# Turning the last four weights inside the last stage, and dividing its first block by head group on VectorE

## The chip, the cores and the metric

The kernel runs on one core of one Trainium2 chip. The metric is the device time of one execution in microseconds (us). Engines are called TensorE (PE in the rows), VectorE (DVE), ScalarE (ACT), GpSimd (POOL) and SyncE (SP, which here issues every DMA). A granted clock of 1.00 is TensorE at 2.4 GHz, 0.50 is 1.2 GHz.

## The reference, cut to what matters

```python
def xattn(q_in, mem, mask, Wq, Wk, Wv, Wo):          # 16 heads of 32
    q, k, v = split(q_in @ Wq.T), split(mem @ Wk.T), split(mem @ Wv.T)
    attn = softmax(where(mask, q @ k.T / sqrt(32), -inf))
    return merge(attn @ v) @ Wo.T
def ffn(x, W_r, W_k, W_v, mu_r, mu_k):
    x_prev = x shifted by one token, zeros first
    xr, xk = mu_r * x + (1 - mu_r) * x_prev, mu_k * x + (1 - mu_k) * x_prev
    return sigmoid(xr @ W_r.T) * (relu(xk @ W_k.T) ** 2 @ W_v.T)
x = x + xattn(layernorm(x), ctx, mask, Wq, Wk, Wv, Wo)   # x: 8 x 1024 x 512, f32
x = x + ffn(layernorm(x), W_r, W_k, W_v, mu_r, mu_k)     # weights: 512 x 512, f32
```

## The kernel before, in words

Every product is split: each f32 operand becomes a high half (a rounded copy, made by ScalarE) and a low half (the value less the high half, made by VectorE or GpSimd), and `products` (L36) multiplies low by high, high by low and high by high, 12 matmuls of 128x512 for one output bank.

The program is a row of blocks, each with one instruction stream per engine, and all engines meet at a barrier between two blocks: `prepare_weights` for the first three weights, `project` (q, k and v to DRAM), `attend` (scores, softmax numerators and sums; it leaves the undivided output in the DRAM tensor `attended` and the reciprocals of the sums in `inverse_rows`), then `prepare_weights` again for Wo, W_r, W_k, W_v (the block that the change takes out), and `finish`.

`prepare_weights`, for each of 16 quarter weights n: TensorE turns four 128x128 squares into a PSUM bank (L103), ScalarE copies the bank as the high half (L113), VectorE subtracts it for the low half (L121), and turn n + 4 waits for low half n. Two of the four weights are loaded ("early") during `attend` into `o_nat`; the block's SyncE stream loads the other two into `k_nat`.

`finish` works over 16 blocks of 512 tokens, n = 0 to 15 (batch i, half j). For one block: SyncE loads the attended block into `c_a_in` (1 MB, L791) and the reciprocals, each row broadcast to 32 partitions, into `c_a_half` (four DMAs, 1 MB, L796). GpSimd multiplies the two, "the division" (L843, whole block, 128x2048). ScalarE makes the high half (L908), GpSimd the low half (L847). TensorE multiplies by Wo in four groups of 12 matmuls (`attention_out`, into `c_v`), VectorE adds each to x (L972, `residual`), then computes the statistics of the layernorm (L975, L980, L983), GpSimd raises to the power -0.5 (L849), VectorE normalises (L986), TensorE turns the result (L872), and `mix` makes xk and xr with their halves (L998, L1003, ScalarE L919, L1008). Then TensorE computes the key product (`c_a<-c_xk,ork_w`), ScalarE takes the relu (L931), VectorE squares (L1032), and so on; at the end VectorE multiplies and adds (L1054, L1057) and SyncE stores.

Block 0 has all of this in a row, since nothing else is there to do. From then on a loop over n runs, in which TensorE's order is: key product of n, `attention_out` of n + 1, gate product of n, turn of n + 1, value product of n.

The order inside a block is the order of the code; semaphores hold it together. SyncE's stream in `finish` begins: the two `c_mu` loads (L818, 512 elements of 4 bytes each), `c_a_in` and `c_a_half` of block 0, `c_x` of blocks 0 and 1, then, once `c_a_half` of block 0 is split, `c_a_in` of block 1, and, once `attention_out(0)` is done, `c_a_half` of block 1.

Of the kernel before, what the change touches and what calls it, by code (L numbers as in the profile page):

```python
# [6 lines left out]
F32 = mybir.dt.float32  # L7
# [707 lines left out]
def finish(nc, x, attended, inverse, mu, wo, wr, wk, wv, ident, spare, out):  # L715


    with ExitStack() as ctx:
# [12 lines left out]
        mixed = [sb(f"mixed{c}", [P, BLK]) for c in range(C)]  # L731
        xk = [sb(f"xk{s}", [P, C, BLK], F32R) for s in range(2)]
        xr = [sb(f"xr{s}", [P, C, BLK], F32R) for s in range(2)]
        act_sq = [sb(f"act_sq{o}", [P, BLK]) for o in range(C)]
        kact = [sb(f"kact{s}", [P, C, BLK], F32R) for s in range(2)]
        gate, final = spare
# [9 lines left out]
        v_bank = [ctx.enter_context(nc.psum_tensor(f"c_v{k}", [P, BLK], F32)) for k in range(4)]  # L746
        mu_loaded = sem("mu_loaded")
# [37 lines left out]

        @block.sync
        def _(sp):
# [13 lines left out]
            def stage(i, j, after):  # L803
                n = NB * i + j
                if after:
                    sp.wait_ge(a_high, n + 2)
                    sp.wait_ge(a_low, n + 2)
# [8 lines left out]

            for k in range(2):
# [18 lines left out]
        def _(pool):  # L836
# [8 lines left out]
            def low_and_power(n):  # L845
                pool.wait_ge(a_high, n + 1)
                nc.gpsimd.tensor_tensor(a_half[1][:], a_in[:], a_half[0][:].bitcast(F32), ALU.subtract).then_inc(a_low, 1)  # L847
                pool.wait_ge(variance_made, n + 1)
# [6 lines left out]
            low_and_power(NB * B - 1)  # L855

        @block.tensor
        def _(pe):
            def attention_out(n, before):

                pe.wait_ge(a_low, n + 1)
# [33 lines left out]

            attention_out(0, 0)
            turn(0)
            with pe.Fori(0, NB * B - 1) as n:
# [4 lines left out]
        def _(act):  # L903
            def a_split(n, first=False):
                act.wait_ge(a_divided, n + 1)
                if not first:
                    act.wait_ge(o_done, n * TT)
# [8 lines left out]
            def mix_split(n, k):  # L916
                for c in range(C):
                    act.wait_ge(mix_made, n * (2 * C) + (k * C + c + 1))
                    nc.scalar.activation((xk, xr)[k][0][:, c, :], mixed[c][:], ACT.Copy).then_inc(mix_high, 1)  # L919
# [208 lines left out]
```

## Time and profile before

| | |
|---|---|
| time, median of 3 runs | 3184.07 us (3182.38 to 3185.74) |
| the profiled execution's own time | 3186.76 us |
| its span in the trace | 3185.0 us |
| what lies around the span | 1.76 us |
| mean granted clock of TensorE | 0.977 |
| TensorE busy with matmuls | 3055.9 us, 96% of the span |

The span is from the first to the last instruction. Busy shares are means over stages with different limits, so a stage is read by its own rows: when an engine starts, and what ended the wait before it. Times in rows are counted from the start of the span.

### The profile page before, as it was taken

To read this page: it belongs to the slowest core of one execution; us is meant where nothing else is said; L and a number is where in the kernel's file an instruction comes from. 1 tells how busy PE (TensorE), PEld (TensorE's weight loads), DVE (VectorE), ACT (ScalarE), POOL (GpSimd) and SP (SyncE) were. 2 spreads that over 40 slices of the span, in tenths; PEclk is the share of its full clock that TensorE was granted. 3 is DMA by queue.
4 is the path that set the end of the run, shared out by engine and by line. 5 is a ranking of instruction groups with operands and counts; after the bars stand their busy time and mean duration, and the time that the engine had idled before them with its cause. 6 is when DMAs were issued, how large, how long until landed. Compare 5 with 4: busy or idle time off the path is not lost. (4 is left out here: it accounts for less than half of the span.)

```text
span 3185.0 us, 46801 instructions
## 1 busy us (share of the span) xinstructions
PE 3055.9 (96%) x16048; PEld 2006.3 (63%) x16048; DVE 2160.8 (68%) x3793; ACT 1553.2 (49%) x2891; POOL 1780.6 (56%) x1355
## 2 busy tenths in 40 slices
PE   6999999789999999999999999999966999999998
PEld 5888888645555555555555555555524888888887
DVE  4554445277777777777777777777724777777775
ACT  2222222136666666666666666666642433443342
POOL 0000000049999999999999999999952222222120
PEclk8999999979999999999999999999987999999999
DMA  4655555353232323232323232333112133223221
GB/s 177 209 204 202 209 186 197 138 129 95 68 95 68 95 68 95 69 95 69 98 74 96 74 93 77 86 83 81 48 58 81 61 99 105 77 81 105 92 66 53
DMA packets 209966, 331.14 MB, mean 104 GB/s; under 512 B 40064, under 2 KB 74952, under 8 KB 209800
## 3 DMA queue, kind: packets, MB, share of 16 engines
q1 hardware_dynamic: 209800, 329.06, 34.5%
q8 instruction: 88, 1.44, 0.2%
q14 instruction: 78, 0.64, 0.1%
HBM read 209.20 MB, written 118.10 MB: 103 GB/s over the span
## 5 line engine op out<-in xcount | busy, mean ns | idle before, releaser
L682 DVE TENSOR_REDUCE b_part_max<-b_m 128x1 f32<-128x512 f32 x2048 | 1260.0, 679 | 408.4 <-PE b_m L597 408.3
L639 POOL TENSOR_TENSOR b_acc<-b_acc,b_prob 128x512 f32<-128x512 f32 x1024 | 1274.6, 1300 | 0.0
L668 ACT ACTIVATE b_prob<-b_score 128x512 f32<-128x512 f32 x2048 | 1039.2, 623 | 300.3 <-PE b_score L558 182.8
L558 PE MATMUL b_score<-b_q_stack,b_k_stack 99*128 99x512 f32 x2048 | 843.4, 417 | 14.2 <-DMA b_q_stack<-b_max_half 13.1
L597 PE MATMUL b_m<-b_k_stack,b_q_stack 97*128 97x512 f32 x2048 | 816.9, 408 | 23.4 <-DMA b_k_stack<-mask_rows 22.9
L558 PEld LDWEIGHTS b_score<-b_q_stack,b_k_stack 99*128 99x128 f32 x2048 | 385.6, 189 | 368.4 <-issue 211.8
L570 PE MATMUL b_out<-b_prob,b_v_in 128*32 128x512 f32 x4096 | 493.9, 600 | 1.0 <-ACT b_prob L668 1.0
L597 PEld LDWEIGHTS b_m<-b_k_stack,b_q_stack 97*128 97x128 f32 x2048 | 392.9, 192 | 117.8 <-DVE b_part_max L682 47.3
L639 POOL TENSOR_TENSOR b_acc<-b_prob 128x512 f32<-128x512 f32 x256 | 320.6, 1285 | 134.7 <-ACT b_prob L668 134.7
L271 POOL TENSOR_TENSOR a_rstd<-a_variance,a_power 128x4 f32<-128x4 f32 x16 | 16.2, 1011 | 520.9 <-DVE a_variance L321 520.9
L570 PEld LDWEIGHTS b_out<-b_prob,b_v_in 128*32 128x32 f32 x4096 | 107.0, 109 | 238.2 <-issue 175.1
L847 POOL TENSOR_TENSOR c_a_half<-c_a_in,c_a_half 128x2048 fp32r<-128x2048 f32 x16 | 78.1, 4880 | 254.2 <-ACT c_a_half L908 254.2
L36 PE MATMUL c_v<-ork_w,c_a_half 128*128 128x512 f32 x768 | 179.7, 393 | 25.6 <-POOL c_a_half L847 25.6
L36 PE MATMUL c_a<-c_xk,ork_w 128*128 128x512 f32 x768 | 185.4, 400 | 10.0 <-DVE c_xk L1008 7.7
L36 PE MATMUL a_p<-a_xT,qkv_w 128*128 128x512 f32 x768 | 184.3, 396 | 0.0
L36 PE MATMUL c_v<-ork_w,c_kact 128*128 128x512 f32 x768 | 182.9, 397 | 0.0
L36 PE MATMUL a_p<-qkv_w,a_cT 128*128 128x512 f32 x768 | 182.7, 394 | 0.0
L36 PEld LDWEIGHTS c_v<-ork_w,c_a_half 128*128 128x128 f32 x768 | 145.7, 190 | 57.1 <-POOL c_a_half L847 25.8
L36 PE MATMUL c_a<-ork_w,c_xr 128*128 128x512 f32 x768 | 181.7, 395 | 0.0
L36 PE MATMUL a_p<-a_cT,qkv_w 128*128 128x512 f32 x768 | 176.7, 389 | 0.0
L36 PEld LDWEIGHTS c_a<-c_xk,ork_w 128*128 128x128 f32 x768 | 146.2, 191 | 46.6 <-issue 8.1
L849 POOL TENSOR_TENSOR c_rstd<-c_variance,c_power 128x4 f32<-128x4 f32 x16 | 16.1, 1008 | 274.2 <-DVE c_variance L983 274.2
(85 smaller groups left out, 2805.2 us busy)
## 6 DMA issues: line engine op xcount, KB each, us to landing
b_q_stack<-q_half SPq DMA_DIRECT2D x192, 256.0 KB, 4.5
b_k_stack<-k_half SPq DMA_DIRECT2D x384, 128.0 KB
q_half<-a_q_out SPq DMA_DIRECT2D x32, 1024.0 KB, 5.8
k_half<-a_k_out SPq DMA_DIRECT2D x32, 1024.0 KB, 5.4
a_x_in<-in_x_dram SPq DMA_DIRECT2D x16, 1024.0 KB, 7.6
a_c_in<-in_ctx_dram SPq DMA_DIRECT2D x16, 1024.0 KB, 5.5
v_rows<-a_v_out SPq DMA_DIRECT2D x64, 256.0 KB, 2.9
b_v_in<-v_rows SPq DMA_DIRECT2D x32, 512.0 KB, 6.9
```

Of the source, the lines that this page charges most:

```text
L36: last = nc.tensor.matmul(out, stat(s, c), mov(m, c), start=n == 0, stop=n == 3 * C - 1)
L271: nc.gpsimd.tensor_tensor(rstd[:], variance[:], power[:], ALU.pow).then_inc(rstd_made, 1)
L558: nc.tensor.matmul(score[place(n, u) % RING][:], k_stack[p][:, h, kc * P:(kc + 1) * P], q_stack[p][:, n % 2, h, :], start=True, stop=True) ...
L570: last = nc.tensor.matmul(out_bank[h * DH:(h + 1) * DH, :], v_in[p][:, kc, h * DH:(h + 1) * DH], prob[kc][:, h, :], tile_position=(0, h * DH),
L597: last = nc.tensor.matmul(bank[:], q_stack[p][0:STACK, t % 2, h, qt * P:(qt + 1) * P], k_stack[p][0:STACK, h, j * BLK:(j + 1) * BLK], star ...
L639: nc.gpsimd.tensor_tensor(total[:, h, :], prob[0][:, h, :] if kc == 1 else total[:, h, :], prob[kc][:, h, :], ALU.add).then_inc(pool_added, 1)
L668: nc.scalar.activation(prob[kc][:, h, :], score[place(n, u) % RING][:], ACT.Exp).then_inc(read_out, 1)
L682: nc.vector.tensor_reduce(part_max[t % 2][:, col, j:j + 1], bank[:], mybir.AxisListType.X, ALU.max).then_inc(m_free, 1)
L847: nc.gpsimd.tensor_tensor(a_half[1][:], a_in[:], a_half[0][:].bitcast(F32), ALU.subtract).then_inc(a_low, 1)
L849: nc.gpsimd.tensor_tensor(rstd[:], variance[:], power[:], ALU.pow).then_inc(rstd_made, 1)
```

## The change

The separate `prepare_weights` block for the last four weights is gone. Its work is now in `finish`, whose streams therefore begin right behind `attend`:

- Wo and W_k are now the weights loaded during `attend`. Their eight turns are the first work of TensorE in `finish` (into the `c_v` banks), with ScalarE (`weight_high`) and VectorE (`weight_low`) behind them, as before.
- W_r and W_v are loaded by `finish` into `c_act_sq` and `c_mixed`, which are made one tensor each for this. Their eight turns are put into `attention_out(0)`, two behind each of its four groups of products, into the two `c_a` banks. In VectorE's stream the two low halves stand behind the residual of the group.
- Block 0's division, high half and low half are done in four pieces by head group (128x512 each): VectorE divides and makes the low half, ScalarE the high half, one piece ahead of the other. GpSimd does neither for block 0 any more; for blocks 1 to 15 it does both as before.
- SyncE's stream in `finish` begins with `c_a_in` and `c_a_half` of block 0, then W_r, `c_x` of block 0, W_v, the two `c_mu`, `c_x` of block 1.

```diff
-            load_a(0, 0)
-            load_inverse(0, 0)
-            load_x(0, 0)
             load_x(0, 1)
-            sp.wait_ge(a_high, 1)
-            sp.wait_ge(a_low, 1)
+            sp.wait_ge(first_high, G)
+            sp.wait_ge(first_low, G)
             load_a(0, 1)
...
-            divide(0)
-            with pool.Fori(0, NB * B - 1) as n:
-                low_and_power(n)
+            raise_power(0)
+            divide(1)
+            with pool.Fori(1, NB * B - 1) as n:
+                low(n)
+                raise_power(n)
                 divide(n + 1)
...
+            def turn_weight(m, bank):
+                k, c = m // C, m % C
+                if c == 0:
+                    pe.wait_ge(w_loaded[k], 16)
+                for o in range(C):
+                    last = nc.tensor.transpose(bank[:, o * P:(o + 1) * P], w_in[k][:, o, c * P:(c + 1) * P], ident[:])
+                last.then_inc(w_turned, 1)
+
             def attention_out(n, before):
...
                 for tt in range(TT):
                     pe.wait_ge(v_free, n * (2 * TT) + (before + tt + 1))
                     products(nc, v_bank[tt][:], lambda s, c: a_half[s][:, c, tt * P:(tt + 1) * P],
                              lambda s, c: wo[s][:, c, :]).then_inc(o_done, 1)
+                    if isinstance(n, int) and n == 0:
+                        for m in later_turns(tt):
+                            if m >= 2 * C + 2:
+                                pe.wait_ge(w_low, m - 1)
+                            turn_weight(m, a_bank[m % 2])
...
+            for m in range(2 * C):
+                if m >= 4:
+                    pe.wait_ge(w_low, m - 3)
+                turn_weight(m, v_bank[m % 4])
+            pe.wait_ge(w_low, 2 * C)
             attention_out(0, 0)
             turn(0)
+            pe.wait_ge(w_low, 4 * C)
...
+            for m in range(2 * C):
+                weight_low(m)
+            dve.wait_ge(a_loaded, 16)
+            dve.wait_ge(inverse_loaded, 16 * HG)
+            for g in range(G + 1):
+                if g < G:
+                    nc.vector.tensor_tensor(a_in[:, g, :], a_in[:, g, :], a_half[1][:, g, :].bitcast(F32), ALU.mult
+                                            ).then_inc(first_divided, 1)
+                if g:
+                    dve.wait_ge(first_high, g)
+                    nc.vector.tensor_tensor(a_half[1][:, g - 1, :], a_in[:, g - 1, :], a_half[0][:, g - 1, :].bitcast(F32),
+                                            ALU.subtract).then_inc(first_low, 1)
             dve.wait_ge(mu_loaded, 32)
...
                     nc.vector.tensor_tensor(x1[j][:, tt, :], v_bank[tt][:], x1[j][:, tt, :], ALU.add).then_inc(v_free, 1)
+                    if isinstance(n, int) and n == 0:
+                        for m in later_turns(tt):
+                            weight_low(m)
...
-            with ExitStack() as space:
-                nat1, loaded1 = weight_space(nc, space, "k", len(later) - early)
-                prepare_weights(nc, "ork", later, nat + nat1, loaded + loaded1, w, ident, identity_made, early)
```

TensorE, from the end of `attend` to the end of the second group of `attention_out(0)`: before it had this (`ork_bank` are the banks of the block that goes, L373 is the end of `attend`).

```order
 L373 UNCONDITIONAL_BRANCH
-L93 UNCONDITIONAL_BRANCH
-L103 MATMUL ork_bank<-ident,o_nat 128x128 x32
-L103 MATMUL ork_bank<-ident,k_nat 128x128 x32
-L64 UNCONDITIONAL_BRANCH
-L857 UNCONDITIONAL_BRANCH
-L36 MATMUL c_v<-ork_w_0,c_a_half 128x512
```

Now, at the same place (L889 is a turn of a weight; the rows left out between L36 and the next L889 are the rest of the group of 12 products):

```order
+L882 UNCONDITIONAL_BRANCH
+L889 MATMUL c_v<-ident,o_nat 128x128 x32
+L36 MATMUL c_v<-c_w_0,c_a_half 128x512
...
+L889 MATMUL c_a<-ident,c_act_sq 128x128 x8
+L36 MATMUL c_v<-c_w_0,c_a_half 128x512
```

Half of the 64 turns stand ahead of the first product, and eight stand behind each of the four groups of products; the rows of the loop keep their order.

VectorE, the beginning of `finish`: before, the 16 low halves of weights (L121), then nothing of the division.

```order
-L121 TENSOR_TENSOR ork_w_1<-ork_bank,ork_w_0 128x512 x16
-L64 UNCONDITIONAL_BRANCH
-L952 UNCONDITIONAL_BRANCH
-L962 TENSOR_SCALAR c_rest<-c_mu 128x4 x2
-L963 MEMSET c_xT 128x4
-L972 TENSOR_TENSOR c_x_0<-c_v,c_x_0 128x512 x4
-L975 BN_STATS c_stats<-c_x_0 128x6 x4
```

Now (L1020 low half of a weight, L1029 division, L1033 its low half, L1047 residual):

```order
+L1020 TENSOR_TENSOR c_w_1<-c_v,c_w_0 128x512 x8
+L1029 TENSOR_TENSOR c_a_in<-c_a_in,c_a_half 128x512 x2
+L1033 TENSOR_TENSOR c_a_half<-c_a_in,c_a_half 128x512
...
+L1033 TENSOR_TENSOR c_a_half<-c_a_in,c_a_half 128x512 x2
+L1037 TENSOR_SCALAR c_rest<-c_mu 128x4 x2
+L1038 MEMSET c_xT 128x4
+L1047 TENSOR_TENSOR c_x_0<-c_v,c_x_0 128x512
...
+L1020 TENSOR_TENSOR c_w_1<-c_a,c_w_0 128x512 x2
+L1053 BN_STATS c_stats<-c_x_0 128x6 x4
```

Eight low halves of weights moved behind the residuals, the last two of them between the last residual and the statistics, and eight instructions of the division came in ahead of `c_rest`.

SyncE, the beginning of `finish`: before, behind the two loads of `k_nat` and a barrier, it issued:

```order
-L818 DMA c_mu<-in_L_ffn_mu_r_dram 128x4x1
-L818 DMA c_mu<-in_L_ffn_mu_k_dram 128x4x1
-L791 DMA c_a_in<-attended 128x4x512
-L796 DMA c_a_half<-inverse_rows 32x4x512 x4
-L800 DMA c_x_0<-in_x_dram 128x4x512
-L800 DMA c_x_1<-in_x_dram 128x4x512
```

Now, right behind `attend`:

```order
+L809 DMA c_a_in<-attended 128x4x512
+L814 DMA c_a_half<-inverse_rows 32x4x512 x4
+L837 DMA c_act_sq<-in_L_ffn_W_r_dram 128x4x512
+L818 DMA c_x_0<-in_x_dram 128x4x512
+L839 DMA c_mixed<-in_L_ffn_W_v_dram 128x4x512
+L841 DMA c_mu<-in_L_ffn_mu_r_dram 128x4x1
+L841 DMA c_mu<-in_L_ffn_mu_k_dram 128x4x1
+L818 DMA c_x_1<-in_x_dram 128x4x512
```

The two `c_mu` moved from ahead of the attended block to behind the second weight, and two weights of 1 MB stand in between.

## Rows read from the trace of the kernel before

**Rows 1.** The page's head and slices: busy tenths in 40 slices, granted clock.

```profile
span 3185.0 us, 46801 instructions
...
PE   6999999789999999999999999999966999999998
...
PEclk8999999979999999999999999999987999999999
```

**Rows 2.** Chain that ended last, 2380 to 2560 us: start, us, what.

```profile
2382.80 9.18 DMA c_a_half<-inverse_rows
...
2444.90 7.40 PE c_a L36 x24
2452.30 10.91 PE c_v L36 x48
2463.22 11.21 PE c_a L36 x48
```

**Rows 3.** Timeline, the block that goes: start, us, engine, what, [idle before <-releaser].

```profile
2365.07 0.34 SPq L500 DMA_DIRECT2D inverse_rows<-b_inverse  x1
...
2367.00 0.40 SPq L57 DMA_DIRECT2D k_nat<-in_L_ffn_W_k_dram  x1
...
2367.22 5.61 PE L103 MATMUL ork_bank<-ident,o_nat 128*128 128x128 f32 x32 [6.63 <-PEq L373]
...
2370.68 8.62 DVE L121 TENSOR_TENSOR ork_w<-ork_bank,ork_w 128x512 fp32r<-128x512 f32 x14 [0.16 <-ACT ork_w L113]
```

**Rows 4.** Timeline, `finish` up to the key product of block 0.

```profile
2379.57 0.37 SPq L818 DMA_DIRECT2D c_mu<-in_L_ffn_mu_r_dram  x1
...
2380.55 0.50 SPq L791 DMA_DIRECT2D c_a_in<-attended  x1
...
2392.15 4.49 POOL L843 TENSOR_TENSOR c_a_in<-c_a_in,c_a_half 128x2048 f32<-128x2048 f32 x1 [12.46 <-DMA c_a_half<-inverse_rows]
...
2403.21 13.45 PE L36 MATMUL c_v<-ork_w,c_a_half 128*128 128x512 f32 x48 [25.58 <-POOL c_a_half L847]
...
2408.62 0.69 DVE L972 TENSOR_TENSOR c_x<-c_v,c_x 128x512 f32<-128x512 f32 x1 [26.07 <-PE c_v L36]
...
2416.70 0.69 DVE L972 TENSOR_TENSOR c_x<-c_v,c_x 128x512 f32<-128x512 f32 x1 [2.03 <-PE c_v L36]
2417.31 2.46 DVE L975 BATCH_NORM_STATS2 c_stats<-c_x 128x6 f32<-128x512 f32 x4
...
2435.18 7.50 PE L36 MATMUL c_a<-c_xk,ork_w 128*128 128x512 f32 x24 [7.73 <-DVE c_xk L1008]
```

**Rows 5.** One-us windows: PE, PEld, DVE, ACT, POOL busy (x), PEclk, DMA share, GB/s.

```profile
2368.00:2369.00 1.00, 1.00 (x7) 1.00 (x6) 0.02 (x1) 0.60 (x1) 0.00 (x0) 0.50 0.66 156
...
2371.00:2372.00 1.00, 1.00 (x10) 0.82 (x8) 0.94 (x2) 1.00 (x3) 0.00 (x0) 1.00 1.01 391
...
2390.00:2391.00 1.00, 0.00 (x0) 0.00 (x0) 0.00 (x0) 0.00 (x0) 0.00 (x0) 0.50 1.08 223
...
2393.00:2394.00 1.00, 0.00 (x0) 0.00 (x0) 0.00 (x0) 0.00 (x0) 1.00 (x1) 0.50 1.06 389
```

**Rows 6.** The same columns over longer windows.

```profile
2403.00:2406.00 3.00, 2.79 (x7) 2.22 (x8) 0.00 (x0) 0.00 (x0) 0.15 (x1) 0.50 0.46 137
...
2409.00:2412.00 3.00, 3.00 (x15) 2.47 (x14) 1.00 (x2) 0.00 (x0) 0.00 (x0) 1.00 0.00 0
```

**Rows 7.** Timeline, single durations: pieces of 128x512, eight turns, VectorE beside GpSimd.

```profile
2429.70 0.63 ACT L919 ACTIVATE c_xk<-c_mixed 128x512 fp32r<-128x512 f32 x1 [1.62 <-DVE c_mixed L1003]
...
2433.57 1.47 DVE L1008 TENSOR_TENSOR c_xk<-c_mixed,c_xk 128x512 fp32r<-128x512 f32 x2
...
2474.25 1.04 PE L872 MATMUL c_t<-ident,c_xn 128*128 128x128 f32 x8
...
2491.74 6.91 DVE L1057 TENSOR_TENSOR o_nat<-o_nat,c_x 128x512 f32<-128x512 f32 x4
...
2492.00 4.90 POOL L847 TENSOR_TENSOR c_a_half<-c_a_in,c_a_half 128x2048 fp32r<-128x2048 f32 x1 [16.89 <-ACT c_a_half L908]
```

More of the change, by code:

```diff
@@ L712, in _, with finish @@
                 invert(n)
-def finish(nc, x, attended, inverse, mu, wo, wr, wk, wv, ident, spare, out):
+def finish(nc, x, attended, inverse, mu, weights, ident, nat, loaded, out):
     with ExitStack() as ctx:
@@ L730, in finish @@
         part = [sb(f"part{c}", [P, BLK]) for c in range(3)]
-        mixed = [sb(f"mixed{c}", [P, BLK]) for c in range(C)]
+        mixed = sb("mixed", [P, C, BLK])
         xk = [sb(f"xk{s}", [P, C, BLK], F32R) for s in range(2)]
         xr = [sb(f"xr{s}", [P, C, BLK], F32R) for s in range(2)]
-        act_sq = [sb(f"act_sq{o}", [P, BLK]) for o in range(C)]
+        act_sq = sb("act_sq", [P, C, BLK])
         kact = [sb(f"kact{s}", [P, C, BLK], F32R) for s in range(2)]
-        gate, final = spare
+        gate, final = nat
+        w = [[sb(f"w{k}_{s}", [P, C, D], F32R) for s in range(2)] for k in range(4)]
+        wo, wk, wr, wv = w
+        w_in = nat + [act_sq, mixed]
         mus = [sb(f"mu{k}", [P, C]) for k in range(2)]
@@ L746, in finish @@
         v_bank = [ctx.enter_context(nc.psum_tensor(f"c_v{k}", [P, BLK], F32)) for k in range(4)]
+        w_loaded = loaded + [sem(f"w_loaded{k}") for k in range(2)]
+        w_turned = sem("w_turned")
+        w_high = sem("w_high")
+        w_low = sem("w_low")
+        first_divided = sem("first_divided")
+        first_high = sem("first_high")
+        first_low = sem("first_low")
         mu_loaded = sem("mu_loaded")
@@ L784, in finish, with weight_bank, later_turns @@
         block = ctx.enter_context(nc.Block())
+        def weight_bank(m):
+            return v_bank[m % 4] if m < 2 * C else a_bank[m % 2]
+        def later_turns(tt):
+            return range(2 * C + 2 * tt, 2 * C + 2 * tt + 2)
         @block.sync
@@ L903, in _, with weight_high, a_split @@
         def _(act):
[L904 to L907, printed above, removed]
+            def weight_high(m):
+                act.wait_ge(w_turned, m + 1)
+                nc.scalar.activation(w[m // C][0][:, m % C, :], weight_bank(m)[:], ACT.Copy).then_inc(w_high, 1)
+            def a_split(n):
+                act.wait_ge(a_divided, n)
+                act.wait_ge(o_done, n * TT)
                 nc.scalar.activation(a_half[0][:], a_in[:], ACT.Copy).then_inc(a_high, 1)
@@ L942, in stage @@
                     mix_split(n + 1, 1)
-            a_split(0, first=True)
+            for m in range(2 * C):
+                weight_high(m)
+            for g in range(G):
+                act.wait_ge(first_divided, g + 1)
+                nc.scalar.activation(a_half[0][:, g, :], a_in[:, g, :], ACT.Copy).then_inc(first_high, 1)
+            for m in range(2 * C, 4 * C):
+                weight_high(m)
             turned_copy(0)
@@ L959, in _, with weight_low @@
             dve.sem_inc(stored, 16)
+            def weight_low(m):
+                dve.wait_ge(w_high, m + 1)
+                nc.vector.tensor_tensor(w[m // C][1][:, m % C, :], weight_bank(m)[:], w[m // C][0][:, m % C, :].bitcast(F32),
+                                        ALU.subtract).then_inc(w_low, 1)
+            for m in range(2 * C):
+                weight_low(m)
[9 more added lines that the diff above has]
+                                            ALU.subtract).then_inc(first_low, 1)
             dve.wait_ge(mu_loaded, 32)
@@ L1089, in block_program @@
         with ExitStack() as scope:
-            later = [wo, wr, wkf, wvf]
-            early = len(later) // 2
+            later = [wo, wkf, wr, wvf]
+            early = 2
             nat, loaded = weight_space(nc, scope, "o", early)
@@ L1096, in block_program @@
                    attended.ap(), later[:early], nat, loaded)
-            w = [[scope.enter_context(nc.sbuf_tensor(f"ork_w{k}_{s}", [P, C, D], F32R)) for s in range(2)]
-                 for k in range(len(later))]
-            with ExitStack() as space:
-                nat1, loaded1 = weight_space(nc, space, "k", len(later) - early)
-                prepare_weights(nc, "ork", later, nat + nat1, loaded + loaded1, w, ident, identity_made, early)
             finish(nc, x, attended.ap().rearrange("(b g) p t -> b g p t", g=G),
-                   inverse_rows.ap().rearrange("(b g j) h t -> b j h g t", g=G, j=NB), (mu_r, mu_k), w[0], w[1], w[2], w[3],
-                   ident, nat, out)
+                   inverse_rows.ap().rearrange("(b g j) h t -> b j h g t", g=G, j=NB), (mu_r, mu_k), later, ident, nat, loaded,
+                   out)
 _INS = ['x', 'ctx_1024', 'mask_Bx1x1xS2_bf1', 'L0_xattn_Wq', 'L0_xattn_Wk', 'L0_xattn_Wv', 'L0_xattn_Wo',
```

36 lines of the change are left out of this document (23 added, 13 removed).

## The prediction

> **What bounds the kernel now.** I read the page's head and slices first [rows 1]. TensorE is busy 96% of the span; what is to be seen is that the tenths drop to 6 in two slices, 2309 to 2468 us (a slice is 79.6 us), and that the granted clock dips there too. So there is one place in the later half where TensorE stands, and it is where `attend` ends and `finish` begins. The chain of waits says what rules on either side of it [rows 2]: before the loop it goes through a DMA, behind 2444.90 us it is TensorE alone, in pieces of 48 products in 10.91 to 11.21 us with nothing between. In the loop, then, an edit on another engine is worth nothing; what is gained or lost ahead of the first key product goes straight to the end. The time to predict is therefore the start of that key product: 2435.18 us now [rows 4].
>
> The timelines show how it comes about. `attend`'s last DMA is issued at 2365.07, the next block starts at 2367.00, and VectorE makes its last low half at 2370.68 + 8.62 = 2379.30 [rows 3]. Only at 2380.55 is block 0's attended output asked for; the division starts at 2392.15, `attention_out(0)` at 2403.21; it ends at about 2416.66 (13.45 us), and 18.52 us of residual, statistics, turn and mix later the key product starts [rows 4].
>
> **Term 1: the loads start earlier.** The first load of `finish` will be issued where the first load of the removed block is now, 2367.00 [rows 3], not 2380.55 [rows 4]: 13.55 us. It lands as long after its issue as now if nothing changes in the queue. Now that is 11.43 us: from 2380.55 to 2382.80 + 9.18 = 2391.98 [rows 2]. Two things change. The small `c_mu` packets no longer stand ahead; their 1024 elements hold the DMA engines at the start. And behind the reciprocals there are 4 MB (W_r, `c_x`, W_v, `c_x`) and not 2. The windows tell whether what stands behind delays what stands ahead: at 2390 us, with both `c_x` loads long issued, the DMA engines move 223 GB/s, and at 2393, when the reciprocals have landed, 389 GB/s, the rate of the weights at 2371 [rows 5]. The low rate belongs to the broadcast rows and the `c_x` loads come after it, so the queue works in order and the longer tail costs nothing. For the `c_mu` packets I take 0.2 us of gain, bounds 0 and 0.6 us (their two issues take 0.98 us of SyncE, 2379.57 to 2380.55 [rows 4], which the 13.55 us hold already). Landing: 2367.00 + 11.23 = 2378.2 us. Term 1: 13.75 us. VectorE is ready by then: 8 low halves at the pace of 8.62 / 14 = 0.62 us from about 2369 end at 2374.
>
> **Term 2: the division.** Now it is 2403.21 - 2392.15 = 11.06 us: three whole-block instructions one behind the other [rows 4]. New: eight VectorE instructions of 128x512 and four of ScalarE. The nearest rows are the low halves of `mix`, same shape, both inputs in SBUF: 1.47 us for two with a ScalarE copy of 0.63 us between [rows 7], and the pace of 0.62 us of the weights [rows 3]. Written out from the first division: division 0 at 0, division 1 at 0.6, low half 0 at 1.4 (0.69 + 0.63 of ScalarE and the hand-overs), then one each 0.6: division 2, low half 1, division 3 at 3.2, low half 2; high half 3 from 3.9 to 4.5, low half 3 from 4.56 to 5.25. With the hand-over to TensorE 5.3 us. GpSimd must be idle for this to hold: four VectorE instructions took 6.91 us while GpSimd made a low half of 4.90 us [rows 7], where 2.5 would do. It is, since its first instruction for block 0 is the power. If that cover were gone the term would lose 4.4 us. Bounds: 4.9 us (all eight at 0.61) and 6.5. Term 2: 11.06 - 5.3 = 5.75 us. `attention_out(0)` starts at 2378.2 + 0.15 + 5.3 = 2383.7 us, 19.5 us earlier.
>
> **Term 3: turns between the groups.** 24 of the 32 late turns of squares (eight behind each of the first three groups) lie ahead of the last product. Eight turns at the full clock take 1.04 us [rows 7], with the change of operand 1.1: 3 x 1.1 = 3.3 us. Each waits for low half m - 2's bank; between two pairs lie 2.7 us of products, and the pair of low halves needs about 2.5 us after the group (below), so this wait is close but covered. W_r lands 2.7 us behind the reciprocals at 389 GB/s, about 2381, needed at 2389; W_v about 2386, needed at 2398; `c_mu` about 2388 to 2389, needed by VectorE at 2383.7 + 5.4 = 2389.1 (the first residual came 5.41 us after the first product). That one is close. Behind it are queued the low halves that turn m = 10 wants, at about 2393: up to 3 us of lateness cost nothing, beyond that 1 for 1. Bounds of the term: 3.1 us, and 4.0 us, which is 24 turns at 6 a us, the lowest count that fits the window at the half clock [rows 5].
>
> **Term 4: two low halves ahead of the statistics.** Now the statistics start 0.65 us after the last product (2417.31 against 2416.66). New: the residual, then low halves 14 and 15. Turn 14 ends 0.55 us after the group, ScalarE 0.6 each, VectorE's low half 15 starts at +1.85, the statistics at +2.45. Everything behind waits for them, so 1.8 us are on the path; bounds 1.2 (VectorE only: two instructions) and 2.5.
>
> **Term 5: edits at nothing.** GpSimd's division of block 1: its reciprocals are asked for after `attention_out(0)` in both, the power comes before it in both, and ScalarE wants it only behind `mix`, more than 20 us later. One tensor for `c_act_sq` and `c_mixed`: same shapes, same rows. The loop of each engine keeps its rows. In the loop any of this hides behind TensorE.
>
> **Sum.** 13.75 + 5.75 - 3.3 - 1.8 = 14.4 us less. The key product starts at 2420.8. The profiled execution, 3186.76 us, would become 3172.4; it lies 2.7 us above the median of the runs, so the median of 3184.07 becomes 3169.7 us.
>
> **TensorE's clock.** It is at 0.50 for the first products of `attention_out(0)` (7 products begin in 3 us) and at 1.00 from 2409 (15 in 3 us) [rows 6]; the 13.45 us hold that warm-up. New: TensorE stands 11 us ahead of the first product, not 25; it had fallen to 0.50 in the gap now, so I take the same warm-up. What do turns do to the clock? In the removed block TensorE does nothing but turns of 128x128 from 2367.22; it is at 0.50 in 2368 to 2369 and at 1.00 in 2371 to 2372 [rows 5]. Turns alone brought it up, so turns among products should keep it up, and 3.3 us stands.
>
> The Trainium skill says otherwise: TensorE: Matmul & The Clock Gate, Part 4: PE-mode transpose, states that a transpose does not count toward TensorE's activity as a product does, so that the full clock does not engage for it. By that rule the turns between the groups would hold the clock down and the sum would be that of rival B below; this trace disagrees, since its granted clock rose to 1.00 while TensorE did nothing but turns.
>
> **Rivals.**
>
> A. The queue does not work in order under a longer tail, and the reciprocals land with what stands behind them. For: never was so much queued behind them. Against: 223 and 389 GB/s apart. Price: at most the 2 MB that are new in the tail, at 2.7 us each, 5.4 us on the start of the division: 9.0 us less than before, 3175.1 us.
>
> B. The clock stays at 0.50 through `attention_out(0)` with its turns. Seven products in 3 us is 0.43 each: 48 x 0.43 = 20.6 instead of 13.45, and 24 turns at their upper bound 0.7 us more: 7.8 us lost, 6.6 us less than before, 3177.5 us, which is on the edge of what can be told from no change. For: turns carry less work than products. Against: the windows above.
>
> C. Slower. Place: the loop. VectorE's instructions stretch while GpSimd makes a low half (6.91 us for four). If GpSimd enters the loop at another phase to VectorE, its low half could fall on the squares or on the mix in a way that TensorE waits for, in each of 15 trips. Price up to 4.4 us a trip, 66 us; it decides from (14.4 + 6.4) / 15 = 1.4 us a trip on, giving over 3190.4 us; at 2 us a trip 3199.7. Against: the stretch is there now and TensorE does not wait [rows 2]; GpSimd's low half in the loop is released by ScalarE's high half, whose place is the same.
>
> D. The change's second part does nothing (VectorE's pieces wait for ScalarE so that the division is no shorter): 5.75 us less gain, 3175.5 us. Against: the rows of 0.6 us.
>
> **How the numbers follow.** A change under 0.2% (6.4 us) can't be told from none: faster means under 3177.7. My forecast 71%: its own range is 3165 to 3174.5, from the term bounds (upward 0.2 + 1.2 + 0.7 + 0.7 = 2.8 us, downward 0.4 + 0.4 + 0.2 + 0.6 = 1.6 us), the clock's rise, which may come 1 to 2 us earlier or later at the first products and at the key product, and the spread of the runs, 3.4 us. D or a part of it 9%, A 6%, B 9%, C 5%. The range over all reaches to B's edge and leaves out C: 3164.5 to 3177.5. Faster: 71 + 9 + 6 and half of B, 90%; same: the other half of B, 5% with rounding; slower: C, 5%.
>
> **What the changed profile would show.** SyncE's first load of `finish` within 0.5 us of 2367; VectorE's first division at 2378.2 to 2378.6; first product near 2383.7; each eight turns about 1.1 us with the clock at 1.00 after the first group; statistics 2.4 to 2.5 us after the last product; key product near 2420.8; loop trips as long as now. Wrong would make it: a division later than 2380, a granted clock of 0.50 behind the second group, VectorE waiting for `c_mu` well beyond 2390, or TensorE idle in the loop.

## The result, and the profile after

The changed kernel takes 3162.04 us (median of 4 runs, 3159.60 to 3164.19) against 3184.90 us of the kernel before, measured beside it (4 runs, 3182.38 to 3186.20): ratio 0.9927, 95% interval 0.9913 to 0.9942. That is 22.9 us less, where 14.4 were forecast. The time lies under the range of the prediction, whose lower end was 3164.5. Ratios and intervals, here and below, leave out the one execution that was slower than the rest without a known cause: one of six of `a_div_pool`, 6702.54 us.

The page's head and slices, to set beside [rows 1]: the two thin slices of TensorE are 8 and 6 now, not 6 and 6.

```profile
span 3162.4 us, 46838 instructions
...
PE   6999999779999999999999999999986999999998
...
PEclk8999999979999999999999999999987999999999
```

The timeline of the beginning of `finish`, engine by engine as in [rows 3, 4].

```profile
2365.90 0.34 SPq L500 DMA_DIRECT2D inverse_rows<-b_inverse  x1
...
2367.83 0.40 SPq L809 DMA_DIRECT2D c_a_in<-attended  x1
...
2372.12 4.55 SPq L841 DMA_DIRECT2D c_mu<-in_L_ffn_mu_r_dram  x1
...
2378.50 1.29 DVE L1029 TENSOR_TENSOR c_a_in<-c_a_in,c_a_half 128x512 f32<-128x512 f32 x2 [3.25 <-DMA c_a_half<-inverse_rows]
...
2383.87 5.10 PE L36 MATMUL c_v<-c_w,c_a_half 128*128 128x512 f32 x12 [10.31 <-issue]
...
2388.81 1.03 PE L889 MATMUL c_a<-ident,c_act_sq 128*128 128x128 f32 x8
...
2400.02 0.69 DVE L1047 TENSOR_TENSOR c_x<-c_v,c_x 128x512 f32<-128x512 f32 x1 [1.32 <-PE c_v L36]
...
2402.29 2.46 DVE L1053 BATCH_NORM_STATS2 c_stats<-c_x 128x6 f32<-128x512 f32 x4
...
2406.70 6.22 DVE L1064 TENSOR_SCALAR c_xn<-c_x,c_moments,c_rstd 128x512 f32<-128x512 f32 x4 [1.21 <-POOL c_rstd L871]
2407.23 4.50 POOL L863 TENSOR_TENSOR c_a_in<-c_a_in,c_a_half 128x2048 f32<-128x2048 f32 x1 [0.57 <-DMA c_a_half<-inverse_rows]
...
2422.54 7.32 PE L36 MATMUL c_a<-c_xk,c_w 128*128 128x512 f32 x24 [5.73 <-DVE c_xk L1086]
```

The first division begins at 2378.50, the first product at 2383.87, 5.37 us later. The key product of block 0 begins at 2422.54, 12.64 us earlier than in [rows 4]. `attend` ended 0.83 us later in this execution (its last DMA is issued at 2365.90, not 2365.07 [rows 3]), so counted from there the stretch is 13.47 us shorter. The span is shorter by 3185.0 - 3162.4 = 22.6 us. So 10.0 us came behind the start of the key product, where the prediction had put nothing. The row that shows where is in the chain of waits in the loop (start, us, what), one trip of the kernel before:

```profile
2617.25 11.19 PE c_v L36 x48
2628.44 11.20 PE c_a L36 x48
2639.64 10.92 PE c_v L36 x48
2650.56 11.21 PE c_a L36 x48
```

and one of the changed kernel:

```profile
2602.65 10.93 PE c_v L36 x48
2613.58 10.89 PE c_a L36 x48
2624.47 11.19 PE c_v L36 x48
2635.66 10.90 PE c_a L36 x48
```

Each line is 48 products of one kind. By the order of TensorE's code, behind a turn they are value, key, attention, gate. Before, value, key and gate take about 11.2 us and attention 10.92; after, attention takes 11.19 and the others 10.9. Nothing waits inside these pieces. A trip of the loop (from the first `c_xT` copy of one block to that of the next, 2615.45 to 2662.28 before, 2600.86 to 2647.08 after) takes 46.8 us before and 46.2 after.

### The profile page after: what moved, and what is told of

Its sections match the earlier page's. It is cut to its first block and busy times, and to the rows that moved or that the text cites. A ratio compares the mean times of both kernels' runs of the same rounds, so it can differ in the third digit from the quotient of the medians.

```text
span 3162.4 us, 46838 instructions
## 1 busy us (share of the span) xinstructions
PE 3044.8 (96%) x16048; PEld 2006.8 (63%) x16048; DVE 2168.2 (69%) x3801; ACT 1553.5 (49%) x2894; POOL 1773.7 (56%) x1353
## 5 line engine op out<-in xcount | busy, mean ns | idle before, releaser
L36 PE MATMUL c_v<-c_w,c_a_half 128*128 128x512 f32 x768 | 184.5, 399 | 10.3 <-issue 10.3
L36 PE MATMUL c_a<-c_xk,c_w 128*128 128x512 f32 x768 | 180.4, 394 | 8.1 <-DVE c_xk L1086 5.7
L36 PE MATMUL a_p<-a_xT,qkv_w 128*128 128x512 f32 x768 | 182.9, 394 | 0.0
L36 PE MATMUL a_p<-qkv_w,a_cT 128*128 128x512 f32 x768 | 182.7, 394 | 0.0
L36 PE MATMUL c_v<-c_w,c_kact 128*128 128x512 f32 x768 | 178.6, 391 | 0.0
L36 PE MATMUL a_p<-a_cT,qkv_w 128*128 128x512 f32 x768 | 176.8, 389 | 0.0
L36 PE MATMUL c_a<-c_w,c_xr 128*128 128x512 f32 x768 | 176.7, 389 | 0.0
L36 PEld LDWEIGHTS c_v<-c_w,c_a_half 128*128 128x128 f32 x768 | 145.2, 190 | 45.8 <-issue 10.5
L36 PEld LDWEIGHTS c_a<-c_xk,c_w 128*128 128x128 f32 x768 | 146.3, 191 | 39.7 <-issue 6.1
```

The lines of the kernel that those rows point to most:

```text
L36: last = nc.tensor.matmul(out, stat(s, c), mov(m, c), start=n == 0, stop=n == 3 * C - 1)
```

## The experiments

Two theories for the loop. **Placement**: the change moved every tile of the last stage to another address, and a product's pace depends on where its operands lie. The lines of the change that do this move the weights' halves from below the tiles of `finish` to above them:

```diff
+        w = [[sb(f"w{k}_{s}", [P, C, D], F32R) for s in range(2)] for k in range(4)]
...
-            w = [[scope.enter_context(nc.sbuf_tensor(f"ork_w{k}_{s}", [P, C, D], F32R)) for s in range(2)]
-                 for k in range(len(later))]
```

**Structure**: the loop is entered with GpSimd, VectorE and ScalarE at another phase, and that makes it shorter. Below, a kind's time is that of 48 products in the chain; "low" and "high" are places in a partition, in KiB from its start, as the tiles are allocated. A ratio is always to the kernel before, measured together with the run; the changed kernel's own ratio is the 0.9927 above.

**Fine placement.** The place of `c_xT` in a partition is 32 bytes longer than a multiple of 64, so what lies behind it is shifted against what lies below. One line is added to the kernel before, `b_all_even`:

```diff
         xT = sb("xT", [P, C, 1 + BLK])
+        sb("gap", [P, 24])
```

> The kernel before, with one unused tile of 96 bytes behind c_xT, so that every operand of the products of the last stage begins at a multiple of 128 bytes (with the 640 that all share); nothing else moves. Theory (placement): products whose two operands begin at different offsets within 64 bytes run at about 233 ns from start to start, others at 227; before, three of four kinds in the loop are of the slow sort. Expected: all four kinds at 10.9 us for 48, a loop trip of 45.9 to 46.0 us instead of 46.84, and about 14 us less in all, 3170 to 3171 us. Rival (structure: the loop became shorter because the changed code enters it at another phase of GpSimd and VectorE): no change from before, trip 46.84 us.

Measured: 3183.28 us, ratio 0.9996 (0.9987 to 1.0005), no change beyond the interval, where 14 us less were expected. Attention takes 10.90 us and gate 11.17; value and key are as slow as before, too:

```profile
2518.45 11.15 PE c_v L36 x48
2529.60 11.19 PE c_a L36 x48
```

`b_kact_odd` adds `sb("gap2", [P, 8])` ahead of kact to that.

> As b_all_even, but the two halves of kact begin 32 bytes further. Theory (placement): the value product alone (kact by the turned W_v) takes 11.2 us for 48, the key, attention and gate products 10.9; trip about 46.2 us; about 9.5 us less than before. Rival (all operands behind some address are slower, whatever their partner): no kind differs from its neighbours. Rival (structure): as before in all.

Measured: 3182.57 us, ratio 0.9995 (0.9986 to 1.0004); value 11.20, key 11.16, attention 10.91, gate 11.17 us. `a_all_even` is the changed kernel with the same gap.

> The changed kernel with the same unused 96 bytes behind c_xT. Theory (placement): its one slow kind, the attention product, falls from 11.2 to 10.9 us for 48; 16 x 0.28 = 4.5 us less than the changed kernel, about 3157.5 us; the start of the first key product where it is in the changed kernel. The difference to b_all_even is then what the change itself gives: 13 us. Rival (structure): 3162 us as the changed kernel.

Measured: 3159.93 us, ratio 0.9923 (0.9909 to 0.9936), which overlaps the changed kernel's; the attention product still takes 11.16 us. `a_all_odd` adds `sb("gap0", [P, 8])` ahead of `c_a_in`.

> The changed kernel with 32 unused bytes ahead of c_a_in and 96 behind c_xT, so that both operands of all four products begin 32 bytes off a multiple of 64. Theory (the two operands of a product must match): all four kinds at 10.9 us, about 3157.5 us, as a_all_even. Rival (each operand must begin at a multiple of 64): all four at 11.2 us or more, 3176 us or more.

Measured: 3159.63 us, ratio 0.9923 (0.9910 to 0.9937); attention 11.16, the others 10.9. Alignment within 64 or 128 bytes is not the cause: my first form of the placement theory fell, and the slow kinds kept their places in all four. What alignment moves is at most 0.05 us in 48 products of a slow kind (attention 11.16 instead of 11.19, key 11.16 instead of 11.20, gate 11.17 instead of 11.21).

**Coarse placement.** The second form was that the distance of the two operands counts. `b_placed_as_after` is the kernel before with the tiles of the changed one: its separate block, its order and its divisions stay.

```diff
-        mixed = [sb(f"mixed{c}", [P, BLK]) for c in range(C)]
+        mixed = sb("mixed", [P, C, BLK])
...
         gate, final = spare
+        w = [[sb(f"w{k}_{s}", [P, C, D], F32R) for s in range(2)] for k in range(4)]
+        wo, wk, wr, wv = w
...
+        prepare_weights(nc, "ork", later, spare + [act_sq, mixed], loaded, w, ident, identity_made, 2)
```

> The kernel before, with its separate block for the weights, its order and GpSimd's division, but the tiles of the last stage (and the halves of the weights) at the addresses that they have in the changed kernel; the block loads its two late weights into c_act_sq and c_mixed, and W_k is now the second early weight. Theory (coarse placement: a product whose two operands lie 0x19820 bytes or more apart in a partition takes 233 ns from start to start, one with 0x14000 or less 227): the kinds take what they take in the changed kernel, 48 in 10.9 us but for the attention product with 11.2; trip 46.20 us, 9.6 us less over 15 trips and 0.9 in the last stage: about 3174 us; the key product of block 0 starts where it does before. Rival (structure: the changed code enters the loop at another phase): trip 46.8 us, 3184.5 us.

Measured: 3174.46 us, ratio 0.9967 (0.9955 to 0.9979). The chain is that of the changed kernel:

```profile
2614.61 10.93 PE c_v L36 x48
2625.55 10.89 PE c_a L36 x48
2636.43 11.19 PE c_v L36 x48
2647.62 10.90 PE c_a L36 x48
```

The other way round, `a_w_low` allocates the weights first in the changed kernel:

```diff
+        w = [[sb(f"w{k}_{s}", [P, C, D], F32R) for s in range(2)] for k in range(4)]
         a_in = sb("a_in", [P, G, BLK])
...
         gate, final = nat
-        w = [[sb(f"w{k}_{s}", [P, C, D], F32R) for s in range(2)] for k in range(4)]
```

> The changed kernel with the halves of the weights at the low addresses of before and the other tiles above them, as before. Theory (coarse placement): key, gate and value products slow (11.2 us for 48), attention fast (10.9); trip 46.8 us; 9 to 10 us more than the changed kernel, about 3171.5 us. Rival (structure): 3162 us, trip 46.2 us.

Measured: 3170.32 us, ratio 0.9954 (0.9940 to 0.9968), with the four times of the kernel before:

```profile
2602.27 11.19 PE c_v L36 x48
2613.46 11.20 PE c_a L36 x48
2624.66 10.92 PE c_v L36 x48
2635.59 11.21 PE c_a L36 x48
```

From the start of the key product of block 0 to the end of the last product the traces have 742.02 us before, 742.02 in `a_w_low`, 732.06 in the changed kernel and 732.16 in `b_placed_as_after`: 9.9 to 10.0 us go with the placement, whatever the structure. The structure theory falls for this difference.

**Distance or region.** `a_near` puts the tiles that no product reads lowest and the operands next to each other:

```diff
-        a_half = [sb(f"a_half{s}", [P, G, BLK], F32R) for s in range(2)]
...
         mixed = sb("mixed", [P, C, BLK])
+        act_sq = sb("act_sq", [P, C, BLK])
+        a_half = [sb(f"a_half{s}", [P, G, BLK], F32R) for s in range(2)]
         xk = [sb(f"xk{s}", [P, C, BLK], F32R) for s in range(2)]
         xr = [sb(f"xr{s}", [P, C, BLK], F32R) for s in range(2)]
-        act_sq = sb("act_sq", [P, C, BLK])
         kact = [sb(f"kact{s}", [P, C, BLK], F32R) for s in range(2)]
         w = [[sb(f"w{k}_{s}", [P, C, D], F32R) for s in range(2)] for k in range(4)]
```

> The changed kernel with c_a_half, c_xk, c_xr and c_kact next to each other below the weights, so that each is 0x10000 bytes from its partner and the tiles that no product reads lie lowest. Coarse placement (distance, or a low region against a high one): all four kinds at 10.9 us, trip 45.9 us, 4.5 us less than the changed kernel, 3157.5 us. Rival (the slow kind is not set by addresses): one kind stays at 11.2, 3162 us.

Measured: 3156.12 us, ratio 0.9910 (0.9894 to 0.9925), a trip of 45.9 us; value takes 10.93, key 10.88, gate 10.90, and the attention product is fast now:

```profile
2667.47 10.88 PE c_v L36 x48
```

`a_kact_far` allocates, behind the same idle tiles, the high half of W_o, then kact, a_half, xk, xr, then the other weights.

> As a_near, but kact is put below the other operands, 0x1a000 bytes from the turned W_v and still above 0x19a00; the others are 0xc000 or less from their partners (the high half of W_o lies at 0x17aa0, its low half at 0x29aa0, with c_a_half at 0x1daa0). Distance theory: the value product alone takes 11.2 us for 48; trip 46.2 us. Region theory (slow when one operand is below about 0x18280 and the other above 0x27aa0): value at 10.9 us, trip 45.9 us.

Measured: 3157.14 us, ratio 0.9912 (0.9897 to 0.9927). The value product is fast with its operands 104.0 KiB (0x1a000 bytes) apart, more than the 102.0 KiB (0x19820) of the slow key product before; the others take 10.88 to 10.90:

```profile
2646.56 10.93 PE c_v L36 x48
```

So distance falls, region stands; this value product is the one pair that parts the two. Two further kernels, one execution each (3167.85 and 3166.65 us, 3185.20 before), bounded the regions. `a_partner_mid` allocates W_o and W_k first, then the idle tiles, a_half, xk, xr, W_r, kact, W_v.

> The changed kernel with W_o and W_k low (32.6 to 64.6 KiB of a partition) and their partners in the stretch that no product has shown yet: c_a_half at 126.7 to 142.7 KiB, c_xk at 142.7 to 158.7 KiB; the gate and value products have both operands above 158 KiB. Region theory (one operand low, the other above a bound between 128.6 and 158.7 KiB is slow): gate and value 10.9 us for 48; attention and key each either 10.9 or 11.2, which sets the bound at 128.6 to 142.7, 142.7, or 158.7 KiB. A graded price (growing with the address) would show one of them between the two.

```profile
2624.39 11.20 PE c_v L36 x48
...
2659.75 11.19 PE c_a L36 x48
```

Value and gate take 10.92 us, key 11.19, attention 11.20: a partner at 126.7 to 142.7 KiB already costs the full price. `a_low_partner` allocates a_in, x1, xn, a_half, xk first and the weights last.

> The changed kernel with the weights high (158.7 to 222.7 KiB), c_a_half at 64.6 to 80.6 and c_xk at 80.6 to 96.6 KiB, xr and kact above 126 KiB. Region theory: attention and key 11.2 us for 48, gate and value 10.9, whichever operand is the stationary one; trip 46.5 us. If the roles of the operands matter, the key product (its low operand is the moving one here, and was the stationary one before) takes 10.9 us.

```profile
2612.31 11.20 PE c_a L36 x48
2623.51 11.20 PE c_v L36 x48
```

Value and gate take 10.93 and 10.90. Key and attention are slow with the roles exchanged: the low operand is for attention the stationary one (a_half, loaded as weights) and for key the moving one (xk, streamed through). So the role does not matter. Where the pairs lay, in KiB, with the time of 48 products:

| pair (kernel) | one operand | the other | us |
|---|---|---|---|
| attention (before) | 32.6 to 48.6 | 104.6 to 120.6 | 10.92 |
| key (before) | 64.6 to 80.6 | 166.7 to 182.7 | 11.20 |
| value (before) | 80.6 to 96.6 | 206.7 to 222.7 | 11.19 |
| attention (after) | 40.6 to 56.6 | 158.7 to 174.7 | 11.19 |
| attention (a_partner_mid) | 32.6 to 48.6 | 126.7 to 142.7 | 11.20 |
| key (a_low_partner) | 80.6 to 96.6 | 174.7 to 190.7 | 11.20 |
| key (after) | 102.7 to 118.7 | 174.7 to 190.7 | 10.89 |
| attention (a_near) | 94.7 to 110.7 | 158.7 to 174.7 | 10.88 |
| value (a_kact_far) | 102.7 to 118.7 | 206.7 to 222.7 | 10.93 |

A product is slow when one operand lies below about 95 KiB and the other above about 127 KiB; between the two is a stretch whose partner, in every pair measured, may lie low or high. Two operands both below 95 KiB were not measured. A kind either pays the full price or nothing: 0.26 us for the value product and 0.3 for the others in 48 products, 5 to 7 ns each. The upper bound lies between 120.6 and 126.7 KiB, since the tile that ends at the one is fast and the tile that begins at the other slow. The lower one is no single address: the tile at 88.6 to 96.6 KiB is slow (key, `a_low_partner`) and the tile at 94.7 to 102.7 fast (attention, `a_near`), although they overlap; the runs fix it by whole tiles alone. Why there are such regions no run shows.

**The beginning of `finish`.** The next three are judged by their rows first, since each moves less than the ratios' intervals can part. `a_low_moved`:

```diff
-                    if isinstance(n, int) and n == 0:
+                    if isinstance(n, int) and n == 0 and tt < TT - 1:
                         for m in later_turns(tt):
                             weight_low(m)
...
                 nc.vector.tensor_scalar(variance[:], moments[:, :, 1], EPS, None, ALU.add).then_inc(variance_made, 1)
+                if isinstance(n, int) and n == 0:
+                    for m in later_turns(TT - 1):
+                        weight_low(m)
                 dve.wait_ge(rstd_made, n + 1)
```

> The changed kernel, in which VectorE makes the last two low halves of weights behind the variance of block 0 (where it waits for GpSimd's power anyway) and not ahead of the statistics. Theory (the 2.4 us that block 0 lost between statistics and key product are a collision: the statistics came 1.7 us later, so that normalising fell on GpSimd's division of block 1, 6.22 us for four instructions instead of 1.92): the statistics start about 0.65 us after the last product instead of 2.31, normalising takes about 2 us, the first c_part of mix is stretched to about 3.5 us as before, and the key product starts 3.5 to 4 us earlier than in the changed kernel; about 3158.5 us. Rival (the two low halves cost their own time alone): 1.7 us earlier.

Measured: 3161.22 us, ratio 0.9920 (0.9907 to 0.9933). The timeline:

```profile
2398.04 0.69 DVE L1047 TENSOR_TENSOR c_x<-c_v,c_x 128x512 f32<-128x512 f32 x1 [1.32 <-PE c_v L36]
2398.65 2.46 DVE L1053 BATCH_NORM_STATS2 c_stats<-c_x 128x6 f32<-128x512 f32 x4
...
2401.75 1.28 DVE L1020 TENSOR_TENSOR c_w<-c_a,c_w 128x512 fp32r<-128x512 f32 x2
2403.05 1.91 DVE L1067 TENSOR_SCALAR c_xn<-c_x,c_moments,c_rstd 128x512 f32<-128x512 f32 x4
...
2406.87 3.62 DVE L1079 TENSOR_SCALAR c_part<-c_xT,c_rest 128x512 f32<-128x512 f32 x2 [1.90 <-ACT c_xT L964]
```

Normalising takes 1.91 us again, and GpSimd's division of block 1, at 2405.29 here, falls on `c_part` instead, as before. From `attend`'s last DMA issue to the key product it is 53.29 us (2363.36 to 2416.65), in the changed kernel 56.64: 3.35 us shorter, a little under the 3.5 to 4 that the collision theory expected, and twice the rival's 1.7. By place: from the last residual to the statistics 1.66 us less (the two low halves' own time), from the statistics to the key product 2.25 less (the collision), and ahead of the last residual 0.56 more. The median is about 2 us under the changed kernel's by the ratios, inside the intervals.

The profiled execution, 3156.66 us, is the fastest of its five, and 1.6 us of that lie in TensorE's clock. In the middle of block 0's key product TensorE waits for ScalarE. In the changed kernel it waits 2.42 us, the granted clock is 0.70 in the two us from 2432 and 0.50 in the two behind them, and the second half of the product takes 7.37 us (first line); here it waits 1.84 us, the clock stays at 1.00, and it takes 5.75 (second line):

```profile
2432.27 7.37 PE L36 MATMUL c_a<-c_xk,c_w 128*128 128x512 f32 x24 [2.42 <-ACT c_act_sq L981]
```

```profile
2426.39 5.75 PE L36 MATMUL c_a<-c_xk,c_w 128*128 128x512 f32 x24 [1.84 <-ACT c_act_sq L981]
```

From the key product to the end the trace therefore has 730.5 us instead of 732.06, with the same four times of 48 products. `a_mu_first` has the same (730.5). So the moment at which an edit lets the key product begin and pause can be worth 1.6 us: that much is left of the structure theory.

`a_div_pool` puts `divide` and the low half of block 0 back on GpSimd, whole, and ScalarE's high half whole between them.

> The changed kernel with block 0's division and low half back on GpSimd and all three steps whole. Theory: from the first division to the first product 11.1 us instead of 5.4, and nothing else moves: 5.7 us more than the changed kernel, about 3167.5 us. Rival (the pieces hid little, because something else was as late): less than 3 us more.

Measured: 3170.70 us, ratio 0.9949 (0.9936 to 0.9962).

```profile
2378.99 4.50 POOL L875 TENSOR_TENSOR c_a_in<-c_a_in,c_a_half 128x2048 f32<-128x2048 f32 x1 [10.58 <-DMA c_a_half<-inverse_rows]
...
2390.10 2.47 PE L36 MATMUL c_v<-c_w,c_a_half 128*128 128x512 f32 x5 [16.07 <-issue]
```

11.11 us from division to product instead of 5.37: the pieces are worth 5.74 us, and the stretch from `attend`'s last DMA issue to the key product is 62.62 us, 5.98 more than with them.

`a_mu_first` issues the two `c_mu` loads ahead of `c_a_in`.

> The changed kernel with the two c_mu loads ahead of c_a_in again. Theory (the small packets hold the queue): SyncE issues c_a_in 1.0 us later and the reciprocals land another 0.9 us later after it, so that the first division and the key product come 1.9 us later; about 3164 us, and SyncE no longer takes 4.55 and 3.29 us to issue them. Rival (the 0.9 us came from elsewhere, as from GpSimd's slower start): 1.0 us later only.

Measured: 3166.27 us, ratio 0.9936 (0.9923 to 0.9949). SyncE's stream and the first division:

```profile
2368.57 0.40 SPq L836 DMA_DIRECT2D c_mu<-in_L_ffn_mu_r_dram  x1
...
2369.57 0.50 SPq L809 DMA_DIRECT2D c_a_in<-attended  x1
...
2374.64 7.19 SPq L818 DMA_DIRECT2D c_x<-in_x_dram  x1
```

```profile
2384.27 1.29 DVE L1029 TENSOR_TENSOR c_a_in<-c_a_in,c_a_half 128x512 f32<-128x512 f32 x2 [8.26 <-DMA c_a_half<-inverse_rows]
```

The direction is as expected, the size is not: the division begins 14.70 us after the issue of `c_a_in`, where the changed kernel has 10.67 and the kernel before had 11.60. With 1.0 us of issuing ahead of it that is 5.0 us, not 1.9, and the key product comes 60.86 us after `attend`'s last DMA issue, 4.2 us later than in the changed kernel. The ratio, 2.9 us above the changed kernel's, agrees better than it seems: in the profiled execution 1.5 of the 4.2 come back by the clock, as above. The traces show where a part of the 4.0 us behind the issue went. From the issue of `c_a_in` to the division 3.08 MB are moved here and 2.54 in the changed kernel, and the attended block and the reciprocals are 2.10 of both: more of what stands behind went ahead of the last reciprocals. Why it does so with the small packets ahead stays open.

`a_best` is `a_near` with `a_low_moved`.

> a_near and a_low_moved together. Theory: both gains add, 3156.1 less 3.5 us, about 3152.6 us; trip 45.9 us.

Measured: 3154.28 us, ratio 0.9902 (0.9887 to 0.9916), the fastest version of the study. By the ratios that is 2.5 us less than `a_near`, not the 3.5 expected, and the intervals overlap. The trip is that of `a_near` (key 10.88, attention 10.88, gate 10.90, value 10.91 us) and the key product comes 53.55 us after `attend`'s last DMA issue.

## Why the prediction was wrong

Its forecast of the direction held, its size did not: 22.9 us instead of 14.4. By its own terms, from the rows of the changed kernel:

| term | forecast | measured | from |
|---|---|---|---|
| 1, loads start earlier | 13.75 | 14.48 | 13.55 of moved start (the gap from `attend`'s last DMA issue to `c_a_in` is 1.93 us, not 15.48), and 10.67 us from issue to division instead of 11.60 |
| 2, the division | 5.75 | 5.69 | 11.06 - 5.37; `a_div_pool` 5.74 |
| 3, turns between groups | -3.3 | -2.7 | first product to last residual 16.15 us instead of 13.49 |
| 4, low halves ahead of the statistics | -1.8 | -1.7 | 2.27 us from last residual to statistics instead of 0.61 |
| missing: collision at the normalising | 0 | -2.4 | statistics to key product 20.25 us instead of 17.87 |
| 5, edits at nothing | 0 | +10.0 | key product to the end 732.06 us instead of 742.02 |

These are 23.4 us; `attend`, which the change does not touch, ended 0.8 us later in this execution, and the span is 22.6 us shorter. Up to the key product the terms come to 13.5 us against the 14.4 forecast. That this is so near is in part luck: a loss of 2.4 us was missing, but Term 1 gave 0.7 us more than forecast and Terms 3 and 4 cost 0.7 less.

**The step that failed is Term 5**: "One tensor for `c_act_sq` and `c_mixed`: same shapes, same rows. The loop of each engine keeps its rows." The rows did stay; the products behind them run at another pace, because the weights' halves moved from the bottom of the partition to the top. The term was put at 0 and measured +10.0 us. `b_placed_as_after` and `a_w_low` show this in both directions. What I read in [rows 2] was in fact the sign of it: 48 products in 10.91 us and 48 in 11.21 with nothing between, and I took both for one pace.

**A second step was missing.** Behind Term 4 I carried over the 18.52 us to the key product whole. Delaying the statistics by 1.7 us, with the reciprocals of block 1 asked for at the same point, put normalising under GpSimd's division: 6.22 us for four instructions. Before, it was done when GpSimd began (first two lines), and the division fell on `c_part` (third):

```profile
2421.64 1.92 DVE L986 TENSOR_SCALAR c_xn<-c_x,c_moments,c_rstd 128x512 f32<-128x512 f32 x4 [1.14 <-POOL c_rstd L849]
...
2423.81 4.51 POOL L843 TENSOR_TENSOR c_a_in<-c_a_in,c_a_half 128x2048 f32<-128x2048 f32 x1 [2.21 <-DMA c_a_half<-inverse_rows]
...
2425.46 3.55 DVE L998 TENSOR_SCALAR c_part<-c_xT,c_rest 128x512 f32<-128x512 f32 x2 [1.91 <-ACT c_xT L914]
```

It is not that all four run slower. By the durations in the changed kernel (shortest, median, longest, in ns), one of them took 4.85 us, beginning just before GpSimd's instruction of 4.50 us and ending just behind it, and the others took 0.54:

```profile
L1064 DVE TENSOR_SCALAR c_xn<-c_x,c_moments,c_rstd x4: 535/541/4851, 2406.7 to 2412.4; 128x512 f32<-128x512 f32 x4
```

[rows 7] had that price, and I used it for Term 2 and for rival C in the loop, but did not look for the pair here. `a_low_moved` moves the collision back to `c_part` and gets 2.25 us of it back, with the 1.66 of Term 4. The Trainium skill names the shared resource: GPSIMD Engine Reference, 1. Specifications, has GpSimd's SBUF interfaces shared with VectorE, with contention for VectorE instructions in a two-port mode or with two SBUF inputs. The rows agree that the two contend: normalising took 6.22 us beside GpSimd and 1.91 without. Beside its scalars it has one SBUF tensor as input, so the second condition does not fit it; whether it ran in a two-port mode no run shows.

**Term 1** was 0.7 us too small, since the division began 10.67 us after the issue of `c_a_in` and not 11.4. Most of that can be spread: the four traces with the order of before have 10.30 to 12.00 us there, the eleven with the order of the change 10.42 to 11.20. That `c_mu` ahead has a price is shown by `a_mu_first`, 14.70 us. **Terms 2, 3 and 4** held within 0.6 us.

**The rivals.** A (the tail delays the reciprocals) did not happen in the changed kernel, though a part of it did in `a_mu_first`: here it is 10.67 us from issue to division, and in the windows (columns as in [rows 5]) 215 GB/s while the reciprocals come and 387 behind them, as before.

```profile
2376.00:2377.00 1.00, 0.00 (x0) 0.00 (x0) 0.00 (x0) 0.00 (x0) 0.00 (x0) 1.00 1.08 215
...
2380.00:2381.00 1.00, 0.00 (x0) 0.00 (x0) 1.00 (x2) 0.46 (x1) 0.00 (x0) 0.50 1.05 387
...
2389.00:2390.00 1.00, 1.00 (x10) 0.96 (x9) 0.69 (x1) 0.55 (x2) 0.00 (x0) 1.00 1.07 387
...
2390.00:2400.00 10.00, 10.00 (x54) 8.27 (x53) 5.25 (x8) 2.71 (x6) 0.00 (x0) 1.00 0.16 61
```

B (the clock stays low with turns between) did not happen either: the granted clock is 1.00 in the window in which the first eight turns end, and 1.00 over the ten us behind it, which hold the turns between the other groups, so these turns did not pull the clock down. The stretch that says more is the first one: from 2367.87 us TensorE did nothing but turns, and its granted clock was 0.50 in 2370 to 2371, 0.83 in the next us and 1.00 in the one behind. The rule of the Trainium skill (TensorE: Matmul & The Clock Gate, Part 4: PE-mode transpose), by which the full clock does not engage for transposes, does not hold for these. C (slower loop) had the right place and the wrong sign and mechanism. D (pieces that gain nothing) fell with `a_div_pool`.

## What to carry to other kernels

An edit that adds, removes or reorders tiles moves the addresses of all that are allocated behind them; when the work is bound by TensorE, compare the pace of one product of each kind before and after, and not only the order of instructions. Here operands of one product kept out of the pair "bottom of the partition, top of the partition" save about 0.3 us in every 48. And when a step is delayed on VectorE, look at what GpSimd does at the new time, not at the old.

## What the runs showed of the hardware that was not expected

- A matmul of 128x512 with its weight load takes 227 ns from start to start or 233 (10.9 or 11.2 us for 48), by the regions in which its two operands lie: 233 when one is below about 95 KiB of the partition and the other above about 127 KiB. The role of the operand and the distance made no difference, and the alignment within 128 bytes at most 0.05 us in 48.
- Four VectorE instructions of 128x512 that read one SBUF tensor took 6.22 us beside a GpSimd multiplication of 4.50 us, and 1.91 us without; one of the four took 4.85.
- With 5 MB of transfers issued ahead of them in 4.3 us (attended block, reciprocals, W_r, `c_x`, W_v), SyncE's two issues of 512 elements of 4 bytes took 4.55 and 3.29 us; ahead of all transfers they took 0.40 and 0.50, and the last `c_x` took 7.19.
- Block 0's key product pauses for ScalarE in its middle. In the changed kernel, after a pause of 2.42 us, the granted clock fell to 0.50 and 24 products took 7.37 us; in `a_low_moved`, after one of 1.84 us, it stayed at 1.00 and they took 5.75.
